# Corner copies on ScalarE, reordered GpSimd step and a two-product norm spread in an 8-core delta-rule kernel

**Profile.** One profiled execution on the slowest core, in us unless ns is written; L12 is line 12 of the kernel. 1 busy time (PEld: TensorE's weight loads), 2 busy tenths in 40 slices (PEclk: granted clock), 3 DMA queues, 4 the chain that ended last, 5 costly groups with the idle time before them and its releaser, 6 DMA issues. The chain is left out here.

```text
span 503.2 us, 22570 instructions; the slowest of 8 cores (498.9 to 503.2 us)
## 1 busy us (share of the span) xinstructions
PE 452.4 (90%) x9300; PEld 348.4 (69%) x9300; DVE 391.1 (78%) x911; ACT 335.0 (67%) x689; POOL 327.7 (65%) x462
## 2 busy tenths in 40 slices
PE   1977588899999999999999999999999999999995
PEld 1656476577777777767676767686767686777674
DVE  5788657868888889898989898989898989753212
ACT  2674364667878787878787878787878786515120
POOL 2146395658787878787878787878787877561101
PEclk9989799969999999999999999999999999999999
DMA  7910001001010101010101001010101000000001
GB/s 243 327 61 2 1 1 38 8 3 40 8 41 8 41 8 39 8 42 10 40 13 39 23 26 35 15 39 9 40 8 39 10 3 9 3 4 7 3 1 43
DMA packets 6436, 16.83 MB, mean 33 GB/s; under 512 B 960, under 2 KB 3136, under 8 KB 5824
## 3 DMA queue, kind: packets, MB, share of 16 engines
q1 hardware_dynamic: 6336, 15.39, 9.7%
HBM read 14.86 MB, written 0.52 MB: 31 GB/s over the span
## 5 line engine op out<-in xcount | busy, mean ns | idle before, releaser
L1455 POOL TENSOR_TENSOR G<-G 128x256 f32<-128x256 f32 (+2 forms) x96 | 72.8, 759 | 79.0 <-PE bank L435 52.6
L1117 DVE SCALAR_TENSOR_TENSOR acc<-bank,smalls,acc 128x510 f32<-128x510 f32 x144 | 106.6, 740 | 8.3 <-ACT acc L804 6.4
L1153 DVE TENSOR_TENSOR KQ<-KQ,G 128x512 f32<-128x512 f32 (+1 forms) x112 | 75.3, 672 | 24.5 <-PE bank L444 12.3
L1463 POOL TENSOR_TENSOR KL<-KL,G 128x256 f32<-128x256 f32 x96 | 64.5, 672 | 6.8 <-PE bank L444 5.9
L435 PE MATMUL bank<-KQ,KL 128*64 128x64 f32 x1280 | 55.8, 230 | 12.8 <-POOL KL L1463 11.9
L872 ACT ACTIVATE M<-bank 128x256 f32<-128x256 f32 x80 | 30.3, 378 | 51.0 <-PE bank L466 43.5
L435 PEld LDWEIGHTS bank<-KQ,KL 128*64 128x64 f32 x1280 | 45.2, 139 | 23.4 <-issue 21.3
L367 PE MATMUL bank<-xh,whi 128*128 128x512 f32 x96 | 47.5, 495 | 2.6 <-POOL wlo L1499 1.6
L1486 POOL TENSOR_TENSOR mb<-cst,b2n 128x128 f32<-128x128 f32 x96 | 43.0, 467 | 9.9 <-DVE b2n L1140 9.9
L804 ACT ACTIVATE acc<-bank,smalls 128x512 f32<-128x512 f32 x48 | 33.0, 688 | 22.2 <-PE bank L369 21.9
L1473 POOL TENSOR_TENSOR osq<-osq,qsq 128x512 f32<-128x512 f32 x16 | 20.6, 1287 | 41.2 <-ACT osq L937 41.2
(11 more groups left out here) (163 smaller groups left out, 1167.2 us busy)
## 6 DMA issues: line engine op xcount, KB each, us to landing
wraw<-wh_dram SPq DMA_DIRECT2D x16, 448.0 KB, 3.2
wo<-wo_dram SPq DMA_DIRECT2D x1, 2048.0 KB, 19.4
slots<-wup_dram SPq DMA_DIRECT2D x1, 1024.0 KB, 9.8
slots<-wgt_dram SPq DMA_DIRECT2D x1, 1024.0 KB, 12.6
slots<-wdn_dram SPq DMA_DIRECT2D x1, 1024.0 KB, 14.8
wgb<-wgb_dram SPq DMA_DIRECT2D x16, 64.0 KB, 1.8
xt<-x_dram SPq DMA_DIRECT2D x1, 512.0 KB, 3.3
out_dram<-xt SPq DMA_DIRECT2D x2, 256.0 KB, 2.1
```

Of the source, the lines that this page charges most:

```text
L1117: STT(a, s, smalls[:, u.h, c0 + 3 - j:c0 + 4 - j], a, ALU.mult, ALU.add).then_inc(S[f"cv{j}_{n}"], 1)
L1153: TT2(o, o, g, ALU.mult).then_inc(S[f"kq{2 * h}"], 1)
L1455: GT(G[2 * h][:, :].unsqueeze(2), g2[:, :, 0, :], g2[:, :, 1, :], ALU.mult)
L1463: GT(o, s, g, ALU.mult).then_inc(S[f"kl{2 * h}"], 1)
```

**Timings so far.**

| what | value |
|---|---|
| time, median of 3 runs | 504.14 us (503.76 to 505.11) |
| profiled execution: its own time, its span | 505.34 us, 503.2 us |
| spans of the 8 cores | 498.9 to 503.2 us |
| mean granted TensorE clock of the cores | 0.980 to 0.993 |
| busy: TensorE, VectorE, ScalarE, GpSimd | 452.4 (90%), 391.1 (78%), 335.0 (67%), 327.7 (65%) us |
| idle of TensorE ahead of the level products (line 435), ended by KL of GpSimd (line 1463) | 11.9 us of 12.8 us |
| idle of GpSimd ahead of the G product (line 1455), ended by TensorE's line 435 | 52.6 us of 79.0 us |
| start of the first inverse product (line 466) in two steps that follow each other | 262.54 and 287.24 us |

**Task.**

```python
xn = layernorm(x)                                   # x: 16 x 256 x 256
q, k, v = silu(conv4(xn @ Wq)), silu(conv4(xn @ Wk)), silu(conv4(xn @ Wv))   # 16 heads of 128
g = exp(-softplus(xn @ Wfa @ Wfb + dt_bias) * exp(A_log)); beta = sigmoid(xn @ Wb)
q = l2norm(q) * DK ** -0.5; k = l2norm(k)
def step(S, (qt, kt, vt, gt, bt)):                  # over 256 tokens, S: 128 x 128 per head
    S = S * gt[..., None]
    delta = (vt - kt @ S) * bt
    S = S + outer(kt, delta)
    return S, qt @ S
o = scan(step, 0, ...)
o = o * rsqrt(mean(o * o) + EPS) * norm_w * sigmoid(xn @ Wga @ Wgb)
x = x + o @ Wo + ternary_ffn(xn)                    # expert width 1024
```

**Patch.** ScalarE fills `Tx` earlier and takes its 32-token corners straight from the product bank, in place of VectorE's copies into `Tt`. VectorE makes the first inverse sum ahead of the level-64 scaling and the level-1 masks at the end of the step before. GpSimd makes its G product without waiting for the level product, and its step has a new order. The output norm is spread by two fp32r products with high and low parts in place of one fp32 product.

```diff
@@ TensorE
             def inv_t64(u):
-                now(pe, u, "m64_ok", "s32_ok")
+                now(pe, u, "m64_ok", "corner_ok")
                 for c in range(NC):
-                    last = mm(bM[0:64, 256 + c * 64:256 + (c + 1) * 64], M64[64:128, c, :], Tt[64:128, c, :],
+                    last = mm(bM[0:64, 256 + c * 64:256 + (c + 1) * 64], M64[64:128, c, :], Tx[64:128, c, H:P],
...
                 now(pe, u, "rr_ok")
                 for c in range(NC):
-                    last = mm(bS[:, c * P:(c + 1) * P], rr[:, c:c + 1].to_broadcast([P, P]), const(K_ID, P),
-                              start=True, stop=True)
+                    cols = bS[:, c * P:(c + 1) * P]
+                    mm(cols, rrh[:, c:c + 1].to_broadcast([P, P]), idr[:, :], start=True, stop=False)
+                    last = mm(cols, rrl[:, c:c + 1].to_broadcast([P, P]), idr[:, :], start=False, stop=True)
@@ ScalarE
             def whole_chunks(u):
-                now(act, u, "s32_ok")
+                now(act, u, "s16_ok")
                 before(act, u, "u1_mm")
                 for r in (slice(0, H), slice(H, P)):
-                    A(Tx[r, :, r], Tt[r, :, :], ACT.Copy)
+                    last = A(Tx[r, :, r], Tt[r, :, :], ACT.Copy)
+                last.then_inc(S["tx_ok"], 1)
+            def corners(u):
+                now(act, u, "t32_mm", "tx_ok")
+                for r in (0, H):
+                    rows = slice(r, r + SB)
+                    last = A(Tx[rows, :, r + SB:r + H], join_part(bT, rows, 1), ACT.Copy)
+                last.then_inc(S["corner_ok"], 1)
...
                     inv_m(b, 32)
                 if c:
                     silu(c, "k")
-                    key_squares(c)
                 if b:
+                    whole_chunks(b)
+                    corners(b)
                     gate2(b)
+                    inv_m64(b)
                 if c:
                     silu(c, "q")
+                if b:
+                    inv_t64(b)
+                if c:
+                    key_squares(c)
...
-                if b:
-                    inv_m64(b)
-                    whole_chunks(b)
-                if b:
-                    inv_t64(b)
                 if c:
                     tap(c, "v")
@@ VectorE
                     nc.vector.tensor_copy(Tm[SB:H, :, 0:SB], join_part(bT, slice(SB, H), 0)).then_inc(S["t32_ok"], 1)
-                    for rows in (slice(0, SB), slice(H, H + SB)):
-                        last = nc.vector.tensor_copy(Tt[rows, :, SB:H], join_part(bT, rows, 1))
-                    last.then_inc(S["s32_ok"], 1)
...
-                masks(a, p, 1)
...
+                inv_first(a, p)
                 up(a, 64)
                 masks64(a, p)
                 spare(a.h, 64)
-                inv_first(a, p)
+                inv_turn(a)
...
                     masks_0(c)
+                    masks(c, 1 - p, 1)
                 if b:
                     gate_out(b)
@@ GpSimd
             def up(u, h):
                 if h == 1:
-                    now(gp, u, "g_ready", "silu_k")
-                    before(gp, u, "lv128_mm", "kq4", "kl4")
+                    now(gp, u, "g_ready")
+                    before(gp, u, "kq4", "kl4")
                 else:
-                    now(gp, u, f"lv{h}_mm", f"kl{h}")
+                    now(gp, u, f"kl{h}")
...
                     GT(G[2 * h][:, :].unsqueeze(2), g2[:, :, 0, :], g2[:, :, 1, :], ALU.mult)
+                if h == 1:
+                    now(gp, u, "silu_k")
+                    before(gp, u, "lv128_mm")
+                else:
+                    now(gp, u, f"lv{h}_mm")
...
-                GT(rr[:, :], st[:, :], const(K_NHALF, NC), ALU.pow).then_inc(S["rr_ok"], 1)
+                GT(rr[:, :], st[:, :], const(K_NHALF, NC), ALU.pow).then_inc(S["rr_raw"], 1)
+                now(gp, u, "rr_raw")
+                nc.gpsimd.tensor_copy(rrh[:, :], rr[:, :]).then_inc(S["rr_hi"], 1)
+                now(gp, u, "rr_hi")
+                GT(rrl[:, :], rr[:, :], rrh[:, :].bitcast(F32), ALU.subtract).then_inc(S["rr_ok"], 1)
...
                 up(a, 2)
-                scaled_masks(a, 1)
                 if d:
                     scales(d)
+                scaled_masks(a, 1)
                 spare(a.h, 2)
                 up(a, 4)
                 scaled_masks(a, 2)
                 spare(a.h, 4)
-                up(a, 8)
                 if c and a.h > 0:
                     gate_sum(c)
+                up(a, 8)
                 spare(a.h, 8)
-                norms(a)
                 up(a, 16)
                 spare(a.h, 16)
                 output_weights(a)
                 up(a, 32)
                 spare(a.h, 32)
+                norms(a)
+                up(a, 64)
                 if e:
                     split_gate(e, p)
                     split_keys(p)
                 if c and a.h == 0:
                     gate_sum(c)
-                up(a, 64)
```

More of the change, by code:

```diff
@@ L184, in build @@
         rr = sb("rr", [P, NC])
+        rrh = sb("rrh", [P, NC], F32R)
+        rrl = sb("rrl", [P, NC], F32R)
+        idr = sb("idr", [P, P], F32R)
         bX, bY, bG, bA, bB, bT, bS, bM = [bank(f"bank{i}") for i in range(8)]
@@ L202, in build @@
                     "ksq_ok", "kodd_ok", "v_norm", "q64_ok", "aq_ok", "ax_ok",
-                    "m2_ok", "m4_ok", "m8_ok", "m16_ok", "m32_ok", "m64_ok", "t64_ok", "u0_ok", "u1_ok", "osq_ok", "sg_ok",
+                    "m2_ok", "m4_ok", "m8_ok", "m16_ok", "m32_ok", "m64_ok", "tx_ok", "corner_ok", "t64_ok", "u0_ok", "u1_ok", "osq_ok", "sg_ok",
                     "wh_hi"],
@@ L207, in build @@
                       "kq16", "kq32", "kq64", "kq128", "ev0", "ev1", "ev2", "ev4", "ev8", "ev16", "ev32",
-                      "k64_ok", "t1_ok", "t2_ok", "t4_ok", "t8_ok", "t16_ok", "t32_ok", "s1_ok", "s2_ok", "s4_ok", "s8_ok", "s16_ok", "s32_ok", "r_ok", "og_raw", "st_ok",
+                      "k64_ok", "t1_ok", "t2_ok", "t4_ok", "t8_ok", "t16_ok", "t32_ok", "s1_ok", "s2_ok", "s4_ok", "s8_ok", "s16_ok", "r_ok", "og_raw", "st_ok",
                       "og_ok"],
             "POOL": ["wf_lo", "wh_lo", "g_sum", "os_ok", "kl2", "kl4", "kl8", "kl16", "kl32", "kl64", "kl128", "nh_ok",
-                     "mb0", "mb1", "mb2", "wo_ok", "rr_ok"],
+                     "mb0", "mb1", "mb2", "wo_ok", "rr_raw", "rr_hi", "rr_ok"],
         }
@@ L228, in build @@
                 "wsum_up", "wsum_gate", "wsum_down", "wsum_mm", "scales_ok", "decay_ok", "zeros_ok",
-                "below_ok", "ternary_ok", "sum_0",
+                "below_ok", "ternary_ok", "sum_0", "idr_ok",
                 "ffn_mm", "ffn_silu", "ffn_hid", "hid_hi", "hid_lo"]
@@ L738, in _ @@
             now(pe, gu, "xT_ok")
+            pe.wait_ge(S["idr_ok"], 1)
             low_rank(0, bG).then_inc(S["f_mm"], 1)
@@ L1187, in inv_first, with inv_turn @@
                 now(ve, u, "ev1")
-                before(ve, u, "t64_ok")
+                before(ve, u, "tx_ok")
                 TT2(Tt[:, :, :], L[p][:, 0, :, :], const(K_ID64, H).unsqueeze(1).to_broadcast([P, NC, H]), ALU.add)\
                     .then_inc(S["s1_ok"], 1)
+            def inv_turn(u):
                 now(ve, u, "s1_ok")
@@ L1224, in out_norms @@
                 now(ve, u, "st_mm")
-                before(ve, u, "rr_ok")
+                before(ve, u, "rr_raw")
                 TS(st[:, :], first_columns(bS), P * O_EPS * QK_EPS, None, ALU.add).then_inc(S["st_ok"], 1)
@@ L1408, in first_head @@
                 ternary(1, 1)
+                masks(u, 0, 1)
             gu = whole
@@ L1416, in _ @@
             last.then_inc(S["zeros_ok"], 1)
+            constant_wait(ve)
+            nc.vector.tensor_copy(idr[:, :], const(K_ID, P)).then_inc(S["idr_ok"], 1)
             layer_norm(gu)
@@ L1455, in up @@
                     GT(G[2 * h][:, :].unsqueeze(2), g2[:, :, 0, :], g2[:, :, 1, :], ALU.mult)
+                if h == 1:
[3 more added lines that the diff above has]
+                    now(gp, u, f"lv{h}_mm")
+                if h < 64:
                     o = halves(KL[:, :], h)[:, :, 0, :]
```

**Forecast.** TensorE was taken as the limit of a 24.7 us step; 0.4 + 0.43 - 0.1 = 0.7 us in each of 15 steps, about 11 us, gave 493.5 us, range 487 to 504 us.

**After the run.** The edit hardly moved the run time (+0.36%).

The changed kernel took 507.0 us (median of 20 runs), the kernel before 505.1 us beside it (20 runs): ratio 1.0036, 95% interval 1.002 to 1.0051. The forecast was 493.5 us. The profiled execution took 505.76 us, with a span of 503.9 us on its slowest core.

The account below looks back on a forecast made before the run.

Parts of the forecast that it names:

- a wait that goes: Ahead of TensorE's level-32 products: the 0.88 us idle behind GpSimd's KL product should go, winning 0.4 us a step.
- a cheaper norm spread: Output norm spread on TensorE: eight 128-column fp32r products in about 0.48 us instead of 0.91, winning 0.43 us a step.
- 0.1 us lost: Moved masks and inverse sum, two tiny GpSimd operations and ScalarE's corner copies together cost 0.1 us.
- head and tail unchanged: Start and end of the kernel, outside the 15 steps: unchanged within 0.5 us.
- The rival named in the prediction: Norm spread: 128-column products at quarter rate, 1.92 us for eight; step 0.9 us longer, about 511 us; slower chance 0.12.
- M copy: ScalarE's copy ahead of the level-32 T product, 0.37 us long: could start only about 0.4 us sooner, limiting the gain.
- nearly full: VectorE's level-32 chain was said to have little idle time, though it loses 0.58 us of copies.
- corner copies: VectorE's level-32 chain: 0.58 us of these copies leave it, set against its having little idle time.

**Why the prediction was wrong.**

It said 493.5 us, made of 0.4 us a step for a wait that goes, 0.43 us for a cheaper norm spread and 0.1 us lost, in 15 steps, with head and tail unchanged. Measured were 507.0 us against 505.1, ratio 1.0036 (1.002 to 1.0051). The main cause: neither of the two gains arrived in the length of a step. The spread takes 0.94 us, before 0.91, and the wait moved to the next products that need another engine. The step is 24.80 us on average against 24.73 (24.73 to 24.75 in three variants that differ from the changed kernel by one wait, by some products ahead of the first work, or in the last head alone), and what is added at the end is not paid for.

**The norm spread: the failed term.** The prediction took 0.06 us for an fp32r product of 128 columns, half of the 0.12 us of one with 256. It took 0.11 us. Eight lasted 0.94 us (266.88 to 267.82), where the eight fp32 passes had lasted 0.91. Halving the columns of a product that short won next to nothing, so the term was about zero and not 0.43 us; with the fp32 spread put back into the changed kernel the shortest steps were even 0.06 us shorter (24.47 against 24.53 us). Why 0.11 us is the least is not shown. The rival named in the prediction, a quarter of the rate (0.24 us each), was not it either. (Its price was also added up wrongly: 1.0 us more for the products and 0.3 for the corners, less the 0.4 won, is 0.9 us a step, in 15 steps 13.5 us, which makes about 518 us and not 511.) The two GpSimd operations that make high and low part then come on top: put alone into the kernel before, in which they come later in the step, the two products cost 1.6% (514.2 us). TensorE then waited about 0.2 us a step for the low part, GpSimd's later work came late, and more time went into breaks of TensorE (below).

**The wait ahead of level 32: seen rightly, not worth what it showed.** The wait of TensorE's level-32 products for GpSimd's KL went: idle ahead of the level products fell from 12.8 to 2.8 us. But with GpSimd's power for nh moved behind level 32 in the kernel before, and nothing else, the steps stayed at 24.74 us: 10.0 us of waits for KL between 120 and 430 us became 10.3 us of waits ahead of the next product, which needs ScalarE's M copy. The prediction allowed for that copy, and in the changed kernel it does start 0.44 us sooner, as it said. What it missed stands behind: the level-64 product needs VectorE's copy into `Tm`, which comes behind VectorE's level-32 scaling. In the changed kernel TensorE waited for that copy in 11 of 13 steps, 4.1 us between 120 and 430 us; before, never. VectorE had been idle for 0.14 us ahead of the scaling, so no more than that could be won there, and the scaling started 14.40 us behind the osq copy (one fixed point of the step), before 14.44. The prediction called that chain "nearly full" and still counted 0.4 us. The 0.58 us of corner copies that it set against this stood behind the copy into `Tm` (278.11 against 277.80 us), so that leaving them out could not help it. The reordering itself filled the chain further: with the gate sum ahead of level 8, VectorE's level-8 scaling took 1.00 us instead of 0.69. With the gate sum put back it took 0.69 us, but the kernel 511.6 us, since ScalarE then got its gate late.

The Trainium skill, "SBUF — State Buffer", section "SBUF: two separate sides", says that a port pair is shared by GpSimd and VectorE operations with two inputs in SBUF, and that the one that comes second is blocked until the other ends. The direction agrees: the scaling of 0.99 us began while GpSimd's gate sum ran, 0.44 us before that sum ended, and took 0.30 us longer than the 0.69 us of one that nothing holds up.

**Breaks of the instruction supply: not in the prediction at all.** In its shortest steps the changed kernel is 0.15 us faster than before. That is given back inside the runs of 32x32 products, where TensorE stops, mostly until 1.3 to 1.5 us after a 16 KB packet of its own instructions has landed: 0.38 us a step against 0.10. That the packets cause these breaks rests on this timing alone. Moving all of TensorE's instructions by 128 places gave 0.27 us and 506.3 us (ratio to before 0.9996 to 1.004). But with the last head alone in fp32, where the instructions of the steps stay in their places, the breaks were nearly as few (whole gaps: 4.1 us a core in the changed kernel, 2.8 with moved and 3.3 with unmoved instructions), so that this settles nothing. The changed kernel with one wait less took 508.0 us (breaks 0.30 us a step), the kernel before with one wait more 504.8 us (0.10 us). Why a packet of this part of the step is often asked for 0.9 us later than before stays open.

The Trainium skill, "Runtime: NRT & Kernel Launch", section "Instruction fetch mechanics", says that instructions come in 16 KiB blocks of 256 and that crossing a block's border is mostly hidden. The size agrees (16,384 bytes a packet, 75 packets). Most of the cost is hidden here too, but not all of it: around the 54 packets between 140 and 440 us, 3.8 us a core lay open.

**Head and tail "unchanged within 0.5 us": the tail missed.** Behind the last osq copy an undisturbed core takes 11.43 us instead of 10.96, by the 0.52 us in which high and low part are made. In four of the eight cores the clock fell to its 1.2 GHz level there and made it 12.4 to 13.7 us. Over all ten traces the tail is over 12 us in 30 of 40 cores where the last head has the two products, and in 5 of 40 where it has not. Over all executions the cores' mean clock is 0.980 against 0.986. The mean span of a core grew from 500.8 to 502.6 us; with the last head alone in fp32 it was 501.6, so 1.0 of the 1.8 us came back, but the kernel still took 507.2 us. So the tail explains about half of the mean core's loss and does not, by itself, set the slowest core. Which share of the 1.9 us of that core belongs to breaks, tail and start-up is not settled.

**What to carry to other kernels.**

Before you book a wait as a gain, follow the next two products on the same engine and ask what each of them waits for. Here a wait of 0.88 us a step vanished and the step did not get shorter: with that one move alone, ScalarE's M copy came at the old time to 0.01 us, and with the whole change VectorE's chain did, to 0.04 us. Do not scale a short product's time by its columns: take a row with that width, or leave the term out. And an operation that is hidden in the steady steps still stands in full at the lone end of a pipeline, where here an engine that idled longer also lost its clock in half of the cores.

**What the runs showed of the hardware that I had not expected.**

- An fp32r product with 128x128 weights took 0.11 us with 128 columns, 0.12 us with 256 and about 0.24 us with 512: 128 columns cost almost as much as 256.
- TensorE seems to run out of instructions at times. A run of 32x32 products starts 64 weight loads and products in about 0.38 us; breaks of 0.1 to 1.0 us in such runs mostly ended 1.3 to 1.5 us after an instruction packet had landed, and each packet took about 1.0 us itself.
- The same VectorE multiply took 0.69 us, or 1.00 us while GpSimd's gate sum ran beside it.
- With one operation of GpSimd moved back in its order and nothing else, the steady steps stayed the same and the kernel took about 3 us more; its start-up was 2.3 to 3.9 us longer than in two traces with the old order, with one more stretch at the 1.2 GHz level in seven of eight cores.
